# A graph network's softmax loop: every eighth tile of gathered rows taken from SBUF by one-hot products

## The chip, the core and the metric

The kernel runs on one core of one Trainium2 chip. The metric is the device time of one execution in microseconds; before the change it is 2620.83 us (median of 3 runs, 2620.4 to 2622.08). The engines are named as in the profile: TensorE is PE (its weight loads are PEld), VectorE DVE, ScalarE ACT, GpSimd POOL, SyncE SP.

## The reference

Two layers on a graph of 6250 nodes and 100,000 edges, which come sorted by destination. The first layer makes edge messages by matrix products and adds them up by destination; the change does not touch it. The second is an attention over the edges of each source node:

```python
def _L1_gnn_ref(features, edge_index, W, b, a1_w, a1_b, a2_w, a2_b):
    h = features @ W.T + b
    s1 = h @ a1_w + a1_b[0]
    s2 = h @ a2_w + a2_b[0]
    src, dst = edge_index[0], edge_index[1]
    e = s1[src] + s2[dst]
    e = jnp.where(e >= 0, e, NEG_SLOPE * e)
    m = jax.ops.segment_max(e, src, num_segments=n)
    ex = jnp.exp(e - m[src])
    denom = jax.ops.segment_sum(ex, src, num_segments=n)
    att = ex / denom[src]
    return jax.ops.segment_sum(att[:, None] * h[dst], src, num_segments=n)

x = _layernorm(x + _L0_gnn_ref(...), axis=-1)
x = _layernorm(x + _L1_gnn_ref(...), axis=-1)
```

Each edge needs the row `h[dst]` (128 values and two more, a one and the score s2). Fetching these rows is what the change is about.

## The kernel before

**Up to about 1490 us** the kernel sorts the edges by blocks of 122 source nodes (52 blocks) and runs the first layer, 196 groups of 512 edges. Until about 1540 us it normalises, makes `h_sb`, the rows h of all nodes, in SBUF (inside the tile `arena`, block b at column 131 b, node within the block on the partition), and copies them to DRAM (`h_rows`) for the gathers.

**The softmax loop** then runs over 208 groups of four tiles of 128 sorted edges; each block of sources is filled up to whole groups. Within a block the edges keep the order of their destinations, up to a mixing over 512 neighbours, so a tile's destinations lie close together. `sd` and `ss` hold, for each sorted edge, its destination and its source's place in the block.

For each group g the engines do this, each in its own program order, held together by semaphores:

- POOL (`group1`, L578 to L584; `late_group1` for the last groups): waits until step g-5 of PE is done, then issues four indirect DMAs, one per tile, that fetch 128 rows of h from DRAM into `hg[g % 8]` (the tile `room`; a ring of eight groups).
- SP (`sources`): loads the group's source places, spread over the partitions, for the masks.
- PE (`step1`): `rows(g+2)` turns the scores s2 of group g+2 into a row over all partitions (four products, L986; it waits for the gathers of g+2 and for `v_done`, the maximum of g); `back(g)` brings the sources' scores and maxima to the edges (L997); `attend(g-3)` sums the weighted rows by source (L1007). Then `step_done` counts.
- DVE (`step1`): `update(g-5)` adds the sums to the block's output (L1387), `maximum(g)` and the small steps behind it make the running maximum, `edge_*` the scores of group g-2, `members(g+2)` the mask (L1377), `spread(g-2)` the one-hot of the sources (L1462). In the last 48 groups DVE also does the final average and normalisation of finished blocks (`early`).
- ACT (`step1`): `penalty(g+2)` from the mask (L757), the exponentials, and `scale(g-2)`, the four tiles of rows times their weights (L776).

Of the kernel before, what the change touches and what calls it, by code (L numbers as in the profile page):

```python
# [61 lines left out]
CH = -(-T1 // P)  # L62
TS = CH * P * P
# [9 lines left out]
def build(nc, x, x_t, e, src_pg, dst_pg, dst_g, rel_g, fcT, attn, WT, Wn, b, a1, a1b, a2, a2b, out):  # L73
    with ExitStack() as ctx:
# [12 lines left out]
        h_dram = nc.dram_tensor("h_rows", (NX, HROW), F32).ap()  # L87
# [130 lines left out]
        loc_i = y_high[:, 0:CH * P].bitcast(I32)  # L218
        loc_b = hs[:, :, :].rearrange("p a k -> p (a k)")[:, GE:GE + CH * P // 2].bitcast(BF16)
# [10 lines left out]
        both = z_flat[:, 0:CH * P].bitcast(I32)  # L230
        msg_flat = msg[:, :, :, :].rearrange("p s u k -> p (s u k)")
# [33 lines left out]
        def back_of(k):  # L265
            return (EPS_T[:, 0:2 * TG * PARTS3], FP[0][:, 1, 0:2 * TG * PARTS3])[k % 2]

# [81 lines left out]
        win_step = sem("win_step")  # L349
        n_tr = sem("n_tr")  # L350
# [63 lines left out]

        def meet(eng, p):

            eng.sem_inc(pass_end, 1)
            eng.wait_ge(pass_go, p + 1)
            eng.sem_inc(meet_turn, 1)  # L420
# [5 lines left out]
        def _(sp):  # L426
# [9 lines left out]
            for j, (col, bias) in enumerate(((a2, a2b), (a1, a1b))):  # L436
# [14 lines left out]
                         ).then_inc(s_filled, 16)  # L451

# [37 lines left out]
            for c in range(HCHUNKS):  # L490
                sp.wait_ge(n_hb, HC * (c + 1))
                sp.dma_start(h_dram.rearrange("(b p) k -> p b k", p=BN)[0:PMAIN, HC * c:HC * (c + 1), :],
                             h_sb[0:PMAIN, HC * c:HC * (c + 1), 0:HROW]).then_inc(h_out, 16)
                if c == HCHUNKS // 2:
                    sp.wait_ge(s_loc, 1)
                    sp.dma_start(loc_dram.rearrange("g (u r) -> (g u) r", r=P).rearrange("(c p) r -> p c r", p=P),
                                 loc_b.rearrange("p (c r) -> p c r", r=P)).then_inc(loc_out, 16)
            sp.wait_ge(loc_out, 16)
            for k in range(RSLOTS):
                sources(k, k, True)  # L500

            more = group_count(sp)
            for g in range(RSLOTS, G1_LEAST - S1):
                sources(g, g % S1, False)
            with sp.Fori(G1_LEAST - S1, sp.snap(more + (G1_LEAST - S1 + 1)), S1) as i:
                for k in range(S1):
                    sources(i + k, k, False)

# [13 lines left out]
        def _(pool):  # L522
# [9 lines left out]
            pool.wait_ge(s_filled, 16)  # L532
# [36 lines left out]
            for c in range(HCHUNKS):  # L569
                pool.wait_ge(n_hb, HC * (c + 1))  # L570
                pool.dma_start(h_dram.rearrange("(b p) k -> p b k", p=BN)[PMAIN:BN, HC * c:HC * (c + 1), :],
# [6 lines left out]
            def group1(g, k, lead):  # L578
# [3 lines left out]
                for u in range(TG):  # L582
# [3 lines left out]
            def late_group1(g, k):  # L586
# [3 lines left out]
                for u in range(TG):  # L590
# [4 lines left out]
            for k in range(S1):  # L595
                group1(k, k, True)
            for g in range(S1, I1_FIRST):
                group1(g, g % S1, False)
# [16 lines left out]
        def _(act):  # L615
# [125 lines left out]
            def idx(g, k):  # L741
                act.wait_ge(g_in[k], 16 * TG + (g - k - S1) * 8)
# [36 lines left out]
            def step1(g, k, lead, ahead=True):  # L779
# [14 lines left out]
            penalty(1, 1, True)  # L794
            for k in range(S1):
# [21 lines left out]
            for k in range(S1):  # L817
# [3 lines left out]
                step1(tail + k, k, False, k < S1 - 2)  # L821
# [26 lines left out]
        def _(pe):  # L848
# [129 lines left out]
            pe.wait_ge(n_x1, NS)  # L978

            def rows(g, k, lead):  # L980

                pe.wait_ge(g_in[k], 16 * TG + (g - k) * 8)
# [28 lines left out]
            def step1(g, k, lead, ahead=True):  # L1011
# [5 lines left out]
                mm.then_inc(step_done, 1)  # L1017

# [11 lines left out]
            for k in range(S1):  # L1030
                step1(tail + k, k, False, k < S1 - 2)
# [5 lines left out]
        def _(dve):  # L1037
# [158 lines left out]
            dve.wait_ge(s_filled, 16)  # L1196
# [122 lines left out]
            for c in range(HCHUNKS + 1):  # L1319
# [27 lines left out]
                if c == HCHUNKS // 2 - 2:  # L1347
# [4 lines left out]
                    link(v.tensor_scalar(loc_i, loc_i, 255, P - 1, ALU.bitwise_and, ALU.bitwise_xor))  # L1352
                    v.tensor_copy(loc_b, loc_i).then_inc(s_loc, 1)
# [3 lines left out]
            dve.wait_ge(s_loc, 1)  # L1357
            v.tensor_copy(ssf, ss).then_inc(s_ssf, 1)
# [4 lines left out]
            v.tensor_copy(WP[1][:, 0:1], iota_col[:, :])  # L1363
# [8 lines left out]

            def members(g, k, lead):

                dve.wait_ge(loc_in[k % RSLOTS], 16 + (g - k % RSLOTS) * (16 // RSLOTS))
                v.tensor_tensor(mT[:, k % SLOTS, :], loc_row[:, k % RSLOTS, :], WP[1][:, 0:1].to_broadcast([P, GE]),  # L1377
# [88 lines left out]
            def step1(g, k, lead, at, edge_at, ahead=True):  # L1466
# [19 lines left out]
                if prev:  # L1486
                    spread(*prev)

# [42 lines left out]
            with dve.Fori(G1_LEAST - TAIL - S1, dve.snap(more + (G1_LEAST - TAIL - S1 + D1 + 1)), D1) as i:  # L1531
                half = dve.snap(i & (S1 - D1))
                other = dve.snap(S1 - 2 - half)
                for k in range(D1):
                    step1(i + k, k, False, half + k, half + (k - 2) if k >= 2 else other + k)
# [84 lines left out]
```

## Time and profile before

| | |
|---|---|
| Median of 3 runs | 2620.83 us |
| Profiled execution, first to last instruction (span; its time outside the span is not on the page) | 2618.1 us |
| Busy in the span: DVE, PE, POOL, ACT | 86%, 82%, 73%, 66% |
| Softmax gathers: first at, last at | 1540.62 us, 2579.64 us |
| Softmax gathers on POOL | 832, mean about 945 ns, 0.30 us between them |
| TensorE clock granted, mean of the span | 0.885 |

A busy share is an average over the span; the stretches of the two loops are read apart. In a timeline row the first number is the start, the second the duration (of several instructions where "x8" stands), and the brackets hold the engine's idle time before it and what ended it. "issue" means that nothing in the profile was waited for. The granted clock is a share of 2.4 GHz; 0.50 is 1.2 GHz.

### The profile page before, as it was taken

To read this page: it belongs to the slowest core of one execution; us is meant where nothing else is said; L and a number is where in the kernel's file an instruction comes from. 1 tells how busy PE (TensorE), PEld (TensorE's weight loads), DVE (VectorE), ACT (ScalarE), POOL (GpSimd) and SP (SyncE) were. 2 spreads that over 40 slices of the span, in tenths; PEclk is the share of its full clock that TensorE was granted. 3 is DMA by queue.
4 is the path that set the end of the run, shared out by engine and by line. 5 is a ranking of instruction groups with operands and counts; after the bars stand their busy time and mean duration, and the time that the engine had idled before them with its cause. 6 is when DMAs were issued, how large, how long until landed. Compare 5 with 4: busy or idle time off the path is not lost.

```text
span 2618.1 us, 44445 instructions
## 1 busy us (share of the span) xinstructions
PE 2159.8 (82%) x11261; PEld 1538.3 (59%) x11261; DVE 2255.1 (86%) x5754; ACT 1740.7 (66%) x4973; POOL 1919.3 (73%) x1845
## 2 busy tenths in 40 slices
PE   6999999999999999999999846665666666666664
PEld 3566666666666666666666535565656565556554
DVE  9999999999999999999999976666666666677887
ACT  5888888888888888888888644444444444444446
POOL 2487777777777777777777647777777777777773
PEclk8999999999999999999999877777677767777776
DMA  4233333333333333333333233333333333333343
GB/s 133 78 100 104 104 104 103 106 103 102 103 103 105 104 105 105 103 103 102 103 104 104 65 95 81 80 80 80 81 81 80 81 81 82 79 81 79 80 80 80
DMA packets 156600, 244.04 MB, mean 93 GB/s; under 512 B 40836, under 2 KB 84398, under 8 KB 156226
## 3 DMA queue, kind: packets, MB, share of 16 engines
q1 hardware_dynamic: 97730, 132.55, 17.9%
q0 software_dynamic: 58624, 108.72, 17.5%
q8 instruction: 92, 1.51, 0.2%
q14 instruction: 154, 1.26, 0.2%
HBM read 231.99 MB, written 9.12 MB: 92 GB/s over the span
## 4 chain that ended last, share of the span: by engine, by line
DVE 36%; issue 25%; POOL 18%; PE 7%; DMA 6%; DVEq 5%; ACT 1%; POOLq 0%; SPq 0%; ACTq 0%
POOL room L583 17%; DVE y L1231 17%; DVE hs L1239 9%; DMA room<-h_rows,y 5%; DVEq L1211 4%; DVE room L1255 4%; PE FP L986 3%; DVE accT L1215 2%; PE FP L1007 2%; PE AP L1007 1%; DVE z L1224 1%; DMA room<-h_rows,idx 1%; DVE joh L1205 1%; POOL room L591 1%; DVE room L1247 1%
## 5 line engine op out<-in xcount | busy, mean ns | idle before, releaser
L539 POOL DMA_INDIRECT room<-in_x,pk x784 | 920.7, 1174 | 262.5 <-issue 251.0
L583 POOL DMA_INDIRECT room<-h_rows,y x756 | 714.7, 945 | 235.2 <-issue 216.0
L896 PE MATMUL FP<-fc_sb,room 128*128 128x512 f32 x1568 | 832.3, 612 | 2.2 <-issue 2.2
L905 PE MATMUL WP<-at_p,rel_oh 100*128 100x512 f32 x1568 | 803.5, 594 | 0.0
L986 PE MATMUL FP<-ident,room 128*128 128x128 f32 x1664 | 342.7, 370 | 385.9 <-DMA room<-h_rows,y 351.7
L659 ACT ACTIVATE w_sb<-WP 128x512 f32<-128x512 f32 x784 | 464.1, 592 | 225.0 <-PE WP L905 219.7
L986 PEld LDWEIGHTS FP<-ident,room 128*128 128x128 f32 x1664 | 291.0, 263 | 433.3 <-DMA room<-h_rows,y 387.1
L757 ACT ACTIVATE accT<-accT,neg_big 128x512 f32<-128x512 bf16 x208 | 150.0, 722 | 559.6 <-DVE accT L1377 559.6
L905 PEld LDWEIGHTS WP<-at_p,rel_oh 100*128 100x128 f32 x1568 | 297.8, 190 | 376.5 <-issue 376.5
L1224 DVE TENSOR_TENSOR z<-FP,w_sb 128x1024 f32<-128x1024 f32 x392 | 478.6, 1221 | 1.6 <-ACT w_sb L659 1.0
L1231 DVE SCALAR_TENSOR_TENSOR y<-z 128x2048 f32<-128x2048 f32 x196 | 452.4, 2308 | 0.0
L896 PEld LDWEIGHTS FP<-fc_sb,room 128*128 128x128 f32 x1568 | 266.3, 189 | 43.1 <-issue 2.6
L776 ACT ACTIVATE room<-room,pr 128x129 f32<-128x129 f32 x832 | 266.6, 392 | 6.8
L550 POOL DMA_INDIRECT sorted_edges<-runs,spot_i x196 | 190.4, 972 | 90.6 <-issue 60.5
L666 ACT ACTIVATE boh<-arena,rank_pay 128x52 f32<-128x52 bf16 x784 | 239.8, 378 | 0.0
L1239 DVE TENSOR_TENSOR hs<-y 128x1024 f32<-128x1024 f32 x196 | 238.3, 1216 | 0.0
L915 PEld LDWEIGHTS AP<-doh,room 128*128 128x128 f32 x1568 | 190.6, 192 | 54.1 <-DVE room L1255 54.1
L915 PE MATMUL AP<-doh,room 128*128 128x64 f32 x1568 | 211.9, 278 | 6.8 <-DVE accT L1215 3.9
L676 ACT ACTIVATE dot<-iota_row,dloc 128x64 bf16<-128x64 f32 x784 | 206.3, 336 | 0.0
L1387 DVE SCALAR_TENSOR_TENSOR arena<-arena,decay,AP 128x129 f32 x104 | 36.2, 348 | 175.5 <-PE AP L1007 158.9
L1420 DVE CUSTOM_DVE_ANT_0 hs<-accT,FP 128x512 f32<-128x512 f32 x208 | 142.0, 683 | 17.8 <-PE FP L986 11.8
L1387 DVE SCALAR_TENSOR_TENSOR arena<-arena,decay,FP 128x129 f32 x104 | 36.0, 347 | 124.8 <-PE FP L1007 108.2
(246 smaller groups left out, 3181.6 us busy)
## 6 DMA issues: line engine op xcount, KB each, us to landing
room<-in_e SPq DMA_DIRECT2D x196, 256.0 KB, 2.7
rel_sb<-in_rel_g SPq DMA_DIRECT2D x196, 200.0 KB
z<-sorted_sources SPq DMA_DIRECT2D x208, 128.0 KB, 3.0
room<-in_x,pk POOLq DMA_INDIRECT x784
room<-h_rows,y POOLq DMA_INDIRECT x756
sorted_edges<-runs,spot_i POOLq DMA_INDIRECT x196, 2.0
accT<-in_x_t SPq DMA_DIRECT2D x1, 3125.0 KB, 11.2
h_rows<-arena SPq DMA_DIRECT2D x13, 227.5 KB, 2.8
```

The lines of the kernel that those rows point to most:

```text
L539: pool.indirect_dma_start(xg[:, k, u, 0:P], None, x[:, :], bass.IndirectOffsetOnAxis(ap=pk[:, g, u:u + 1], axis=0)).then_inc(xg_in[k], 16)
L583: pool.indirect_dma_start(hg[k][:, u, :], None, h_dram[:, :], bass.IndirectOffsetOnAxis(ap=sd[:, g * TG + u:g * TG + u + 1], axis=0)).then ...
L659: nc.scalar.activation(w_sb[:, u // 2, u % 2, :], WP[u % 2][:, :], ACT.Copy).then_inc(w_copied, 1)
L666: ins = nc.scalar.activation(boh[:, k % 2, u, :], onehot[:, :, bass.ds(g * TG + u, 1)].rearrange("p b o -> p (b o)"), ACT.Identity, bias=0 ...
L776: nc.scalar.activation(hg[k][:, u, 0:P + 1], hg[k][:, u, 0:P + 1], ACT.Identity, bias=0.0, scale=pr[:, k % 2, u:u + 1]).then_inc(h_scaled, 1)
L896: mm = pe.matmul(FP[u // 2][:, u % 2, :], e_sb[:, k, u, :], fc_sb[:, :], start=True, stop=True)
L905: mm = pe.matmul(WP[u % 2][:, :], rel_oh[:, k % 2, u * P:(u + 1) * P], at_p[:, j, :], start=(j == 0), stop=(j == 1))
L915: pe.matmul(AP_[:, 0:W], msg[:, k % 2, u, :], doh[:, k % 2, u, :], start=(u == 0), stop=False)
L986: mm = pe.matmul(rows_of(k)[:, u * P:(u + 1) * P], hg[k][:, u, P + 1:P + 2].to_broadcast([P, P]), ident[:, :], start=True, stop=True)
L1224: v.tensor_tensor(z[:, h, :, :], FP[h][:, :, :], w_sb[:, h, :, :], ALU.mult).then_inc(z_done, 1)
L1231: v.scalar_tensor_tensor(y[:, :, :, :], z[:, :, :, :], SLOPE0, z[:, :, :, :], ALU.mult, ALU.max).then_inc(y_done, 1)
L1239: v.tensor_tensor(hs[:, :, :], y_all[:, :, 0:D4 // 2], y_all[:, :, D4 // 2:D4], ALU.add).then_inc(hs_done, 1)
```

## The change

Of every second group from group 9 on (odd g, `is_near`), the fourth tile is no longer gathered. Its rows come from `h_sb`, which still lies in SBUF. For each such tile a base block is worked out from the destination of its first edge, and five consecutive blocks (610 nodes) from there are searched: SP loads the tile's 128 edge records into 122 partitions (`near_records`), DVE shifts the destination out of them (`near_shift`), ACT makes five one-hot tiles of 122x128 (`near_onehot`), PE multiplies each with the block's rows and adds the five products up in PSUM (`near_gather`), and DVE adds them, with a tile of stored rows, into the ring (`near_add`). The stored rows (`far_dram`) are for edges whose destination lies outside the five blocks. A counted loop before the steps fetches them on POOL and writes them to DRAM by SP: its count is 1 if no edge of all 128 candidate tiles is outside, otherwise 128. SP loads one such tile per changed group (`far_row`), the tile of zeros where the count is 1.

The parts of the diff that matter (names from the new file):

```diff
+NEAR_W = 5
+NEAR_LOW = 32
+NEAR_FIRST = 9
+NEAR_PER = 2
+NEAR_N = CH * P // (NEAR_PER * TG)
...
+        near_p = WP[1][:, 0:HROW]
+        def is_near(g):
+            return g % NEAR_PER == NEAR_PER - 1 and g >= NEAR_FIRST
...
     # SP
+            n_trips = trip_count(sp)
+            sp.sem_inc(far_put, 16)
+            with sp.Fori(0, n_trips) as j:
+                sp.wait_ge(far_landed, j * 16 + 16)
+                sp.dma_start(far_dram[bass.ds(j * P + P, P), :], far_got).then_inc(far_put, 16)
+                sp.wait_ge(far_put, j * 16 + 32)
...
+            def near_records(g):
+                    sp.wait_ge(near_shifted, g - NEAR_FIRST)
+                sp.dma_start(near_raw[0:BN, :], ...)
+            def far_row(g):
+                r = sp.value_load(far_off[0:1, bass.ds(g, 1)], ...)
+                    sp.wait_ge(near_added, g - NEAR_FIRST)
+                sp.dma_start(far_rows, far_dram[bass.ds(r, P), :]).then_inc(far_loaded, 16)
...
     # POOL
-                for u in range(TG):
+                for u in range(TG - is_near(g)):
                     pool.indirect_dma_start(hg[k][:, u, :], None, h_dram[:, :], ...)
...
+                if k == 1:
+                    n_trips = trip_count(pool)
+                    with pool.Fori(0, n_trips) as j:
+                        pool.wait_ge(far_picked, j + 1)
+                        pool.indirect_dma_start(far_got, None, h_dram[:, :], ...).then_inc(far_landed, 16)
...
     # ACT
+            def near_onehot(g, k):
+                act.wait_ge(near_shifted, near_count(g))
+                for w in range(NEAR_W):
+                    ins = nc.scalar.activation(near_gap[0:BN, w, :], near_dst[0:BN, :], ACT.Abs, bias=...)
+                    act.wait_ge(near_done, g - NEAR_FIRST)
+                nc.scalar.activation(near_oh[0:BN, :, :], near_gap[0:BN, :, :], ACT.Relu, bias=1.0,
+                                     scale=-1.0).then_inc(near_hot, NEAR_PER)
+            def step1(g, k, lead, ahead=True, near=True):
+                if near and is_near(k + 5 + (0 if lead else 2 * S1)):
+                    near_onehot(g + 5, k)
...
     # PE
             def rows(g, k, lead):
+                if not lead and is_near(k + 2 * S1):
+                    pe.wait_ge(near_added, near_count(g))
...
+            def near_gather(g):
+                r = pe.value_load(near_off[0:1, bass.ds(g, 1)], ...)
+                pe.wait_ge(near_hot, near_count(g))
+                    pe.wait_ge(near_added, g - NEAR_FIRST)
+                for w in range(NEAR_W):
+                    mm = pe.matmul(near_p, near_oh[0:BN, w, :], arena[0:BN, bass.ds(r + w * HX, HROW)],
+                                   start=(w == 0), stop=(w == NEAR_W - 1))
+                mm.then_inc(near_done, NEAR_PER)
...
                 mm.then_inc(step_done, 1)
+                if near and is_near(k + 4 + (0 if lead else 2 * S1)):
+                    near_gather(g + 4)
...
     # DVE
+            def near_shift(g):
+                dve.wait_ge(near_loaded, near_count(g) * (16 // NEAR_PER))
+                v.tensor_scalar(near_dst[0:BN, :], near_raw[0:BN, :], 8, None,
+                                ALU.arith_shift_right).then_inc(near_shifted, NEAR_PER)
+            def near_add(g, at):
+                dve.wait_ge(near_done, near_count(g))
+                dve.wait_ge(far_loaded, near_count(g) * (16 // NEAR_PER))
+                dve.wait_ge(step_done, g - 3)
+                v.tensor_tensor(hg_all[:, bass.ds(at, 1), TG - 1, :]..., near_p, far_rows,
+                                ALU.add).then_inc(near_added, NEAR_PER)
...
                 if prev:
                     spread(*prev)
+                if near > 1 and is_near(k + 6 + (0 if lead else 2 * S1)):
+                    near_shift(g + 6)
+                if near and is_near(k + 3 + (0 if lead else 2 * S1)):
+                    near_add(g + 3, (at + 3) % S1 if near_slot is None else near_slot)
```

Before the first step DVE works out, for all 128 candidate tiles at once, the base blocks, the one-hot offsets, the rows outside and the loop's count: 21 instructions, most of 128 elements a partition and one of 640, with two small products on PE between them. PE, ACT, POOL (after the gathers of groups 0 and 1) and SP wait for the count (`s_trips`). The column `iota_col` moves from one PSUM bank to the other, which frees the bank for `near_p`; two small DMAs clear the zero rows early on.

On POOL, in the gathers of the softmax loop from the first group on, the order of before:

```order
L583 DMA room<-h_rows,y 128x130 x32
L583 DMA room<-h_rows,y 128x130 [waits step_done]
L583 DMA room<-h_rows,y 128x130 x3
L583 DMA room<-h_rows,y 128x130 [waits step_done]
L583 DMA room<-h_rows,y 128x130 x3
```

and of the changed kernel (`w_sb` there is the tile that the counted loop fills):

```order
L671 DMA room<-h_rows,y 128x130 x8
L462 TENSOR_LOAD room [waits rel_in1]
...
L690 DMA w_sb<-h_rows,room 128x130 [waits rel_absd]
...
L671 DMA room<-h_rows,y 128x130 x24
L671 DMA room<-h_rows,y 128x130 [waits step_done]
L671 DMA room<-h_rows,y 128x130 x3
L671 DMA room<-h_rows,y 128x130 [waits step_done]
L671 DMA room<-h_rows,y 128x130 x2
```

The counted loop now stands between group 1 and group 2, and from group 9 on every second group has three gathers.

On PE, at the end of an odd step and the start of the next one in the changed kernel (`z_done` stands for `near_hot`, `hs_done` for `near_added`, `rel_abs` holds the blocks' columns, WP is `near_p`):

```order
L1129 MATMUL AP<-room,z 128x129 [waits st_ready,h_scaled,spots_ready]
L1129 MATMUL AP<-room,z 128x129 x3
L1135 TENSOR_LOAD rel_abs
L1135 ISA x2
L1140 ISA [waits hs_done,z_done]
L1140 MATMUL WP<-arena,w_sb 128x130
L1140 ISA
L1140 MATMUL WP<-arena,w_sb 128x130
...
L1108 MATMUL FP<-ident,room 128x128 [waits v_done,g_in2]
```

Between the last product of `attend` and the first of the next `rows` there are now five products (two of them shown) and the load of a register; before, the one followed the other.

On DVE, at the end of an even step and the start of the next in the changed kernel (`y_done` stands for `near_done`, `e_in2` for `far_loaded`):

```order
L1544 TENSOR_TENSOR accT<-z,WP 128x512 [waits loc_in2]
L1629 TENSOR_TENSOR w_sb<-WP,y 128x512
L1646 TENSOR_TENSOR room<-WP,w_sb 128x130 [waits e_in2,step_done,y_done]
L1549 TENSOR_LOAD blk_i
L1549 ISA x2
L1554 ISA [waits st_ready,decay_ready,step_done]
L1554 SCALAR_TENSOR_TENSOR arena<-arena,decay,AP 128x129
```

The addition L1646 stands between `spread` (L1629) and the register load of the next `update`; nothing stood there before.

## Rows read from the trace of the kernel before

**Rows 1.** The page: span, and busy time of each engine (share, instructions).
```profile
span 2618.1 us, 44445 instructions
...
PE 2159.8 (82%) x11261; PEld 1538.3 (59%) x11261; DVE 2255.1 (86%) x5754; ACT 1740.7 (66%) x4973; POOL 1919.3 (73%) x1845
```
**Rows 2.** Stretches: length, PE, PEld, DVE, ACT, POOL busy, clock, DMA, GB/s.
```profile
1600.00:2340.00 740.00, 473.73 (x2956) 434.32 (x2957) 489.05 (x2517) 340.69 (x1192) 559.26 (x594) 0.75 0.36 81
2340.00:2580.00 240.00, 155.98 (x960) 142.66 (x960) 194.96 (x1015) 112.30 (x395) 181.79 (x192) 0.73 0.37 78
```
**Rows 3.** The page, costliest groups: busy, mean ns, idle before, releaser.
```profile
L583 POOL DMA_INDIRECT room<-h_rows,y x756 | 714.7, 945 | 235.2 <-issue 216.0
```
**Rows 4.** Timeline of POOL: the first and the last gather of the loop.
```profile
1540.62 1.04 POOL L583 DMA_INDIRECT room<-h_rows,y  x1 [5.05 <-issue]
...
2579.64 0.94 POOL L591 DMA_INDIRECT room<-h_rows,idx  x1 [0.30 <-issue]
```
**Rows 5.** Waits, 1800 to 2340 us: total us, times, longest.
```profile
PE FP L986 <- DMA room<-h_rows,y: 191.9, 100, 3.9
...
DVE arena L1387 <- PE AP L1007: 93.4, 39, 4.6
```
**Rows 6.** Chain that ended last, 2500 to 2618 us: start, us, what.
```profile
2509.60 4.61 DMA room<-h_rows,idx
...
2519.60 2.48 DMA room<-h_rows,idx
```
**Rows 7.** Timeline of DVE: the set-up's last instruction; one step's ends.
```profile
1540.11 0.38 DVE L1370 CAST room<-accT 128x248 bf16<-128x248 f32 x1
...
2006.85 0.35 DVE L1387 SCALAR_TENSOR_TENSOR arena<-arena,decay,AP 128x129 f32 x1 [3.49 <-PE AP L1007]
...
2009.45 0.68 DVE L1462 TENSOR_TENSOR z<-WP,y 128x512 f32<-128x512 f32 x1
```
**Rows 8.** DVE by line: ns minimum/median/maximum, first and last start, shapes.
```profile
L1519 DVE TENSOR_SCALAR arena<-arena,rstd,nmr x18: 331/344/457, 2575.2 to 2608.6; 122x128 f32<-122x128 f32 x18
...
L1382 DVEq TENSOR_LOAD <-blk_i x208: 298/304/1165, 1571.1 to 2600.6; - x104
...
L1387 DVE SCALAR_TENSOR_TENSOR arena<-arena,decay,AP x104: 333/349/353, 1576.2 to 2601.0; 128x129 f32 x104
```
**Rows 9.** ACT by line, the same columns.
```profile
L776 ACT ACTIVATE room<-room,pr x832: 385/388/406, 1563.8 to 2596.9; 128x129 f32<-128x129 f32 x167
...
L757 ACT ACTIVATE accT<-accT,neg_big x208: 707/722/723, 1541.9 to 2584.1; 128x512 f32<-128x512 bf16 x104
```
**Rows 10.** Timeline of PE: one slow burst and one fast one.
```profile
1702.73 2.08 PE L986 MATMUL FP<-ident,room 128*128 128x128 f32 x8 [3.45 <-DMA room<-h_rows,y]
...
1704.75 2.07 PE L1007 MATMUL AP<-room,w_sb 128*128 128x129 f32 x8
...
1727.08 1.16 PE L986 MATMUL FP<-ident,room 128*128 128x128 f32 x8 [0.77 <-DMA room<-h_rows,y]
...
1728.18 1.14 PE L1007 MATMUL FP<-room,hs 128*128 128x129 f32 x8
```
**Rows 11.** The page, DMA issues: KB each, us to landing.
```profile
z<-sorted_sources SPq DMA_DIRECT2D x208, 128.0 KB, 3.0
```
**Rows 12.** Stretches of 1 us within the two bursts; columns as rows 2.
```profile
1703.00:1704.00 1.00, 1.00 (x6) 1.00 (x7) 0.00 (x0) 0.97 (x5) 0.91 (x1) 0.50 0.39 92
1728.00:1729.00 1.00, 1.00 (x14) 0.99 (x13) 1.00 (x8) 0.00 (x0) 0.95 (x1) 1.00 0.35 67
```
**Rows 13.** POOL's gathers by line, columns as rows 8: first loop, second loop.
```profile
L539 POOL DMA_INDIRECT room<-in_x,pk x784: 940/947/3082, 40.1 to 1476.2; - x196
...
L583 POOL DMA_INDIRECT room<-h_rows,y x756: 940/944/1077, 1540.6 to 2484.5; - x189
```
**Rows 14.** Timeline of POOL and DVE in the first loop, about 1473 us.
```profile
1472.76 1.86 POOL L539 DMA_INDIRECT room<-in_x,pk  x1 [0.30 <-issue]
1473.72 0.28 DVE L1205 TENSOR_TENSOR joh<-iota_row,rank_pay 128x128 f32<-128x128 f32 x1
```

More of the change, by code:

```diff
@@ L413, in group_count, with landed, trip_count @@
             return eng.value_load(more_groups[0:1, 0:1], min_val=0, max_val=G1 - G1_LEAST)
+        def landed(g, k):
+            return 16 * TG + (g - k) * (6 if is_near(k + 2 * S1) else 8)
+        def trip_count(eng):
+            eng.wait_ge(s_trips, 1)
+            return eng.value_load(trips[0:1, 0:1], min_val=1, max_val=NEAR_N)
         def meet(eng, p):
@@ L589, in late_group1 @@
                 pool.sem_inc(pool_turn, 1)
-                for u in range(TG):
+                for u in range(TG - is_near(k + 2 * S1)):
                     pool.indirect_dma_start(hg[k][:, u, :], None, h_dram[:, :], bass.IndirectOffsetOnAxis(
@@ L794, in _ @@
             penalty(1, 1, True)
+            n_trips = trip_count(act)
+            with act.Fori(0, n_trips) as j:
+                act.wait_ge(far_put, j * 16 + 16)
+                nc.scalar.activation(far_col[:, :], far_idx[:, bass.ds(j, 1)], ACT.Copy).then_inc(far_picked, 1)
             for k in range(S1):
@@ L1009, in attend, with step1 @@
                 return mm
[L1011 removed]
+            def near_gather(g):
+                r = pe.value_load(near_off[0:1, bass.ds(g, 1)], min_val=0, max_val=(NS - NEAR_W) * HX)
+                pe.wait_ge(near_hot, near_count(g))
+                if not isinstance(g, int) or g > NEAR_FIRST:
+                    pe.wait_ge(near_added, g - NEAR_FIRST)
[3 more added lines that the diff above has]
+                mm.then_inc(near_done, NEAR_PER)
+            def step1(g, k, lead, ahead=True, near=True):
                 if ahead:
@@ L1534, in _ @@
                 for k in range(D1):
-                    step1(i + k, k, False, half + k, half + (k - 2) if k >= 2 else other + k)
+                    step1(i + k, k, False, half + k, half + (k - 2) if k >= 2 else other + k, True, 2,
+                          half + 3 if k == 0 else other - 1)
             for j in range(TAIL):
                 k = j % S1
-                step1(tail + j, k, False, k, (k - 2) % S1, j < TAIL - 2)
+                step1(tail + j, k, False, k, (k - 2) % S1, j < TAIL - 2, (j + 3 < TAIL) + (j + 6 < TAIL))
                 if j >= 1:
```

128 lines of the change are left out of this document (113 added, 15 removed).

## The prediction

> **What bounds the kernel now.** I read the totals first, then the stretches, then GpSimd's gathers, then who waits for whom. Over the whole span VectorE (DVE, 86%) and TensorE (PE, 82%) look busier than GpSimd (POOL, 73%) [rows 1]. That is an average over two loops with different limits, and the change lies in the second. There the stretch 1600 to 2340 us has POOL 559.3 of 740 us, DVE 489.1, PE 473.7, ACT 340.7 at a granted clock of 0.75; the stretch 2340 to 2580, where DVE also does the early normalisation, has DVE 195.0 of 240, POOL 181.8 [rows 2]. POOL's 76% is in truth 100%: one gather takes 945 ns, and its idle time is put down almost wholly to "issue" [rows 3], that is, to no wait for another engine. The first gather starts at 1540.62 and the last at 2579.64 [rows 4]: 1039.02 us over 831 intervals is 1.250 us from gather to gather, four to a group, 5.00 us a group, 10.00 a pair, through all 208 groups. PE on the other side waits for the rows to land: 191.9 us in 540, and DVE waits for PE [rows 5]. So the gathers set the pace, and everybody else has slack. A group's rows land 2.5 us after its last gather, at times 4.6 [rows 6]; the ring of eight slots covers that.
>
> **What goes.** Groups 9, 11, ... 207 issue three gathers for four: 100 gathers of 832. On POOL's line that is 100 x 1.250 = 125.0 us. A pair of groups then needs 7 x 1.250 = 8.75 us of POOL.
>
> **What comes on POOL.** The counted loop runs once or 128 times, by whether any row of the 128 candidate tiles lies outside its five blocks. That depends on the data alone. I sorted the edges of the reference's inputs (its default seed) as the kernel does: the largest distance from a tile's base is 595, the five blocks reach 610, so no row is outside, and the loop runs once. Its single gather costs 1.25. It stands behind the eight gathers of groups 0 and 1, which end at 1540.62 + 8 x 1.25 = 1550.6. Its release is a chain that starts when DVE ends the old set-up at 1540.11 + 0.38 = 1540.5 [rows 7]: 21 DVE instructions, 14 of them of 128 elements at 0.34 each (the row of 122x128 elements) [rows 8], one of 640 at 1.0 (0.38 for 248, scaled) [rows 7], six small ones at 0.2, an estimate, two trips to PE of some 0.5 each that lie partly under DVE's work: 4.8 + 1.0 + 1.2 + 1.0 = 8.0, so 1548.5. Then register loads on SP and ACT one after the other (0.30 each by DVE's row [rows 8], 0.5 with what follows them, an estimate) and a copy of 0.2: about 1549.7. POOL arrives at 1550.6 and pays its own register load, 0.5. Sum: +1.8 us. If the chain is half as long again it ends at 1554, and the term is +5; below, +1.25.
>
> **What comes on the others, per pair of groups.**
> - ACT: five absolute values of 122x128 at 0.39 and one Relu of 640 columns, 0.72 x 640/512 = 0.90 [rows 9]: 2.85. ACT has 340.7/740 x 10.0 = 4.60 a pair [rows 2], so 7.45 of 8.75. They stand at the head of a step, where ACT idles now until DVE's membership mask, and the one-hot has a step and more before PE needs it. Cost zero; without that cover, up to 8.75 - 7.45 would still be left.
> - DVE: a shift of 122x128, 0.34, and the addition of PSUM to the stored far rows, 0.35 by the row of a 128x129 PSUM read [rows 8]: 0.69. DVE has 489.1/740 x 10.0 = 6.61 a pair in the long stretch, 195.0/240 x 10.0 = 8.12 in the last [rows 2].
> - PE: five products of 122x128 by 130 columns, each two passes as the x8 for four products shows. At full clock eight passes take 1.14, at half 2.07 [rows 10]: 1.43 or 2.59 for the ten. PE has 473.7/740 x 10.0 = 6.40 a pair now.
> - SP and DMA: 62 KB of records and 66 KB of stored rows for 66 KB of gather. The 16 DMA engines are busy 0.36 [rows 2], a load of 128 KB lands in 3.0 us [rows 11], and both are asked for two steps ahead, 8.7 us. Cost zero, even at the 4.6 of the slow landing.
>
> DMA: Bandwidth & Descriptors in the Trainium skill (Issuing engines are not separate DMA queues) speaks against the whole idea: all issuers share the 16 engines, and another issuer saves only the issuing time. By that rule the change would bring next to nothing where transfers bound; here the DMA share of 0.36 says that the issuing time is what bounds, so the sum stays.
>
> **The new waits.** The addition stands at the end of an even DVE step and waits for PE's five products, which follow an odd PE step. Behind it on DVE wait the next step's register load (0.30 [rows 8]), the update and the maximum, and for the maximum waits PE's step after next. PE's rows of an odd group wait for the addition too, but they waited already for a maximum that comes later on DVE, so that wait is nothing new. With DVE at 3.3 us a step (2006.85 to 2010.13 [rows 7]) and PE at full clock (2.24 for rows, row sums and attention, 1727.08 to 1729.32 [rows 10]), DVE ends its even step 3.3 after PE's even step, the products end at 2.24 + 1.43 = 3.7, the addition at 4.1, the register load adds about 0.25 beyond it, and the odd step with the shift ends at 8.0: below 8.75. At half clock (4.09, 1702.73 to 1706.82) the products end at 6.7 and the odd step at 11.0. So all hangs on the clock. It is half speed in the burst after 3.45 us of idle PE and full in the one after 0.77 [rows 10, 12]. A pair of 8.75 with 2 x 2.24 + 1.43 = 5.9 of work at full clock leaves 2.8 of idle in two or three pieces, against 3.45 in one piece today. I take mostly full clock, with a half-speed burst here and there that the ring (some 3 us of slack) largely swallows: 0.1 us a pair in the 76 pairs before the last stretch, +8; bounds 0 and 0.75 (the slow pair 11.0 in a third of them), +57.
> In the last 24 pairs DVE needs 8.12 + 0.69 + 0.25 = 9.06, over 8.75, and some hand-overs: I take 9.3, +0.55 x 24 = +13; bounds 0.3 and 1.25 (no gain left at all), +7 and +30.
>
> **Sum**, against the profiled span of 2618.1: -125.0 + 1.8 + 8 + 13 = -102.2, so 2515.9. The page gives the span alone; the median of the runs, 2620.83, lies 2.7 above it and I carry that over: **2519 us**. Best ends: -125 + 1.25 + 0 + 7 gives 2504; even with no loss in the last stretch it is 2497. Bad ends together: -125 + 5 + 57 + 30 = -33, 2588.
>
> **Rivals.**
> 1. *The addition's wait sets the pace.* PE falls to half clock in every second pair and DVE, held in order behind the addition, makes 11.0 there and 8.75 otherwise: 9.9 a pair, next to nothing gained in the 76, and 9.9 for 10 in the 24 too: 2610; with a third of the pairs slow it is 9.5, a gain of 50 less 2: 2573. For it: DVE and PE would both be at 85 to 90% of the pair. Against: PE idle gaps get shorter, not longer.
> 2. *The clock stays low, the end on the other side.* PE's own work at half clock is 2 x 4.09 + 2.59 = 10.8 a pair, over today's 10.0; with the addition in the chain 11.0: 100 x 1.0 + 2 = +102, **2723 us**, slower. It decides from a mean clock at which 5.9/clock passes 10.0, 0.59. Against: a PE that bounds never idles, and then the rows show full clock.
> 3. *The counted loop runs 128 times.* A gather, its landing of 2.5, a store and hand-overs of 1.25 + 2.5 + 2.8 + 0.9 = 7.4 each, one after another, while PE waits for the first far row: 127 x 7.4 = +940, 3460 us. Only if the inputs timed are others than those I sorted.
> 4. *A gather gets longer.* In the first loop gathers last 947 ns at the median but up to 3082 [rows 13], and one of 1.86 lies over a DVE comparison of two SBUF operands at 1473.72 [rows 14]. If each of the 100 new shifts did that to one gather, 100 x 0.91 = +91: 2610. Against: in the second loop, under other forms of DVE's work, the longest is 1077 [rows 13].
>
> To 4: GPSIMD Engine Reference in the Trainium skill (1. Specifications) says that GpSimd shares SBUF interfaces with VectorE and names two SBUF inputs or a two-port mode as what contends. The addition reads PSUM and one SBUF tile, the shift one SBUF tile; by that rule the addition costs no gather anything, and the shift only if it runs in such a mode, which no row here shows.
>
> **How the numbers follow.** Forecast (gathers pace, DVE in the last stretch) 0.72; rival 1 0.16, rival 4 0.04, rival 2 0.05, rival 3 0.03. The range goes from 2497 (no loss anywhere) to 2585, which takes in the milder half of rival 1 and nearly the bad ends. A measurement of this kernel tells about 0.2%, 5 us, from no change. Faster by more: 0.72 + 0.15 of rival 1 + 0.03 = 0.90; within: 0.02; slower: 0.08.
>
> **What would show it.** Right: about 733 gathers into the tile rows and the trip, still 1.25 us apart, POOL's idle still "issue", the last one near 2478 (1540.6 + 732 x 1.250 + 22); the two stretches with DVE near 83% and over 95%; PE's granted clock above 0.85 in the long one. The set-up: the gap on POOL after the eighth gather under 1 us. Wrong: POOL idle released by PE, so that gathers come late; the addition's idle time before it large and put down to the products; a clock at or under 0.75; gathers of 1.9 us; more than one trip.

## The result, and the profile after

The changed kernel takes **2537.01 us** (median of 4 runs, 2536.4 to 2539.03) against 2621.45 for the kernel before in runs beside it: ratio 0.968, 95% interval [0.9668, 0.9691]. The gain is 84 us where the prediction's central value had 102; the time lies 18 us above that value and inside the range. The profiled span falls by 83.0 us.

The page of the changed kernel, span, busy times and three groups (line, engine, operation; busy us, mean ns | idle before, releaser), against [rows 1, 3]:

```profile
span 2535.1 us, 49366 instructions
...
PE 2173.4 (86%) x12265; PEld 1562.1 (62%) x12266; DVE 2299.6 (91%) x5975; ACT 1950.8 (77%) x5574; POOL 1824.8 (72%) x1746
...
L671 POOL DMA_INDIRECT room<-h_rows,y x666 | 628.9, 944 | 220.5 <-issue 184.9
...
L884 ACT ACTIVATE w_sb<-boh 122x640 f32<-122x640 bf16 x100 | 73.6, 736 | 111.3 <-PE WP L1140 108.4
L878 ACT ACTIVATE boh<-w_sb,accT 122x128 bf16<-122x128 int32 x500 | 155.4, 386 | 0.0
```

A gather still takes 944 ns; on ACT an absolute value lasts 0.386 us and the Relu 0.736. The two stretches (length, PE, PEld, DVE, ACT, POOL busy, clock, DMA, GB/s), against [rows 2]; the second one is where DVE also does the early normalisation:

```profile
1600.00:2260.00 660.00, 472.58 (x3777) 443.42 (x3777) 528.92 (x2713) 502.82 (x1665) 498.82 (x529) 0.90 0.44 100
2300.00:2440.00 140.00, 99.21 (x670) 91.16 (x670) 116.68 (x616) 91.30 (x304) 88.77 (x95) 0.83 0.39 83
```

POOL has 498.8 of 660 in the first (the same 76% as before: it is full) and 88.8 of 140 in the second, 63%: there it waits. The timeline of POOL shows the counted loop's single gather (L690) and the last gather (L679), against [rows 4]:

```profile
1550.20 0.94 POOL L671 DMA_INDIRECT room<-h_rows,y  x1 [0.30 <-issue]
1551.56 0.94 POOL L690 DMA_INDIRECT w_sb<-h_rows,room  x1 [0.42 <-issue]
1552.81 0.94 POOL L671 DMA_INDIRECT room<-h_rows,y  x1 [0.30 <-issue]
...
2485.80 0.95 POOL L679 DMA_INDIRECT room<-h_rows,idx  x1 [0.30 <-issue]
```

One trip, 0.12 us beyond its own 1.25, and the last gather at 2485.80 instead of 2579.64. From there to the end of the span it is 49.3 us; before it was 38.5. So the work behind the last gather takes 10.8 us longer, and that much of the gain is lost again.

What ended the idle time from 1700 to 2260 (total us, times, longest), against [rows 5]:

```profile
PE FP L1108 <- DMA room<-h_rows,y: 157.8, 103, 3.4
POOL room L671 <- issue: 123.1, 404, 0.3
...
DVE room L1646 <- issue: 40.9, 39, 3.3
DVE arena L1554 <- PE FP L1129: 31.7, 26, 3.0
```

PE still waits for rows to land, as before, and the addition (L1646) has 40.9 us of idle time ahead of it. The profile puts this down to "issue", but it is a wait for the products: in the timelines of PE and DVE the addition starts 0.10 us after they end (2017.14 + 1.28 = 2018.42), and 40 of its 42 waits over 0.1 us from 1700 to 2260 end so:

```profile
2017.14 1.28 PE L1140 MATMUL WP<-arena,w_sb 122*128 x10
```
```profile
2018.52 0.29 DVE L1646 TENSOR_TENSOR room<-WP,w_sb 128x130 f32<-128x130 f32 x1 [0.77 <-issue]
```

None of it reaches POOL. By the starts of all 733 gathers, between gathers there are 1.249 us all through the long stretch; hold-ups beyond 1.25 add up to 0.8 us before 2260, and to 30.2 us from 2260 on. Between 2300 and 2480 the mean distance is 1.50. What ended the idle time from 2300 to 2480:

```profile
PE FP L1108 <- DVE vmax L1587: 51.0, 27, 3.3
...
DVE arena L1554 <- ACT decay L859: 25.6, 32, 1.1
...
POOL room L671 <- PE AP L1129: 14.6, 7, 2.8
POOL room L679 <- PE AP L1129: 14.2, 7, 2.8
```

POOL waits for a step of PE, PE for a maximum of DVE. So DVE sets the pace there, though it is busy only 116.68 of 140, 83%. Its timeline shows where the rest is: one step's end and the next step's first instruction, and a second one with the addition in it:

```profile
2413.47 0.15 DVE L1702 TENSOR_SCALAR rstd<-arena 122x1 f32<-122x1 f32 x1
2413.66 0.16 DVE L1703 RECIPROCAL rstd<-rstd 122x1 f32<-122x1 f32 x1
2414.60 0.35 DVE L1554 SCALAR_TENSOR_TENSOR arena<-arena,decay,FP 128x129 f32 x1 [0.78 <-ACT decay L859]
...
2418.05 0.28 DVE L1646 TENSOR_TENSOR room<-WP,w_sb 128x130 f32<-128x130 f32 x1
...
2418.95 0.16 DVE L1703 RECIPROCAL rstd<-rstd 122x1 f32<-122x1 f32 x1
2419.88 0.35 DVE L1554 SCALAR_TENSOR_TENSOR arena<-arena,decay,AP 128x129 f32 x1 [0.77 <-ACT decay L859]
```

The addition waits for nothing. But each step has a gap of 0.78 ahead of the update L1554. The profile puts it down to `decay` of ACT; e1 below closes the gap without touching `decay`. What fills it are DVE's own instructions for the block's register, L1549, between 2413 and 2415 (ns, first and last start; shorter instructions of the sequencer follow them):

```profile
L1549 DVEq TENSOR_LOAD <-blk_i x1: 305/305/305, 2413.7 to 2413.7; - x1
L1549 DVEq FUSED_REGOPS  x1: 190/190/190, 2414.1 to 2414.1; - x1
```

The load starts when the reciprocal has started (2413.66), and the update cannot be issued before it is through. A pair of steps then takes 10.54 us (2324.94 to 2367.11 for four pairs, in the starts of the update): 8.78 busy (116.68/140 x 10.54), 1.56 in two such gaps, 0.2 in hand-overs. The kernel before has the same gap:

```profile
2558.94 0.16 DVE L1516 RECIPROCAL rstd<-rstd 122x1 f32<-122x1 f32 x1
2559.89 0.35 DVE L1387 SCALAR_TENSOR_TENSOR arena<-arena,decay,AP 128x129 f32 x1 [0.78 <-issue]
```

### The profile page after: what moved, and what is told of

Its sections match the earlier page's. It is cut to its first block and busy times, and to the rows that moved or that the text cites. A ratio compares the mean times of both kernels' runs of the same rounds, so it can differ in the third digit from the quotient of the medians.

```text
span 2535.1 us, 49366 instructions
## 1 busy us (share of the span) xinstructions
PE 2173.4 (86%) x12265; PEld 1562.1 (62%) x12266; DVE 2299.6 (91%) x5975; ACT 1950.8 (77%) x5574; POOL 1824.8 (72%) x1746
## 5 line engine op out<-in xcount | busy, mean ns | idle before, releaser
L671 POOL DMA_INDIRECT room<-h_rows,y x666 | 628.9, 944 | 220.5 <-issue 184.9
L1108 PE MATMUL FP<-ident,room 128*128 128x128 f32 x1664 | 278.2, 319 | 277.3 <-DMA room<-h_rows,y 213.9
L1108 PEld LDWEIGHTS FP<-ident,room 128*128 128x128 f32 x1664 | 238.0, 220 | 312.9 <-DMA room<-h_rows,y 246.0
L884 ACT ACTIVATE w_sb<-boh 122x640 f32<-122x640 bf16 x100 | 73.6, 736 | 111.3 <-PE WP L1140 108.4
L878 ACT ACTIVATE boh<-w_sb,accT 122x128 bf16<-122x128 int32 x500 | 155.4, 386 | 0.0
```

The lines of the kernel that those rows point to most:

```text
L671: pool.indirect_dma_start(hg[k][:, u, :], None, h_dram[:, :], bass.IndirectOffsetOnAxis(ap=sd[:, g * TG + u:g * TG + u + 1], axis=0)).then ...
L1108: mm = pe.matmul(rows_of(k)[:, u * P:(u + 1) * P], hg[k][:, u, P + 1:P + 2].to_broadcast([P, P]), ident[:, :], start=True, stop=True)
```

## The experiments

Two theories were to be tried: that the register load, exposed twice in a pair, is what the last stretch lost (e1, e2, e3, e8, e7, e6), and that the addition's wait for PE is harmless because PE's own work has to exceed POOL's before it matters (e4, e9, e10). Ratios are against the kernel before, run beside each on the same chip.

**e1_load_ahead.** In the last 48 groups DVE loads the register for the next update before the early normalisation instead of behind it; nothing else differs from the changed kernel.

```diff
             for j in range(TAIL):
-                step1(tail + j, ..., (j + 3 < TAIL) + (j + 6 < TAIL))
+                step1(tail + j, ..., (j + 3 < TAIL) + (j + 6 < TAIL), None, r_next)
+                r_next = block_at(tail + (j + 1 - LAG))
```

> The changed kernel; in the last 48 groups DVE loads the register for the next step's update before the early normalisation of a block, not behind it. Theory (register load): in the changed kernel a pair of groups in the last stretch takes 10.5 us on DVE, of which 1.56 is idle before the two updates, 0.78 each, while the register load stands exposed behind the early work; DVE sets the pace there and gathers wait. Then the gap falls from 0.78 to some 0.25, a pair to about 9.5, and the time by 24 x 1.05 = 25, to about 2512 (2505 to 2522). Rival (products): the last stretch waits for PE's five products through the addition; then nothing changes, 2537.

Measured 2508.53 us (2506.32 to 2510.34), ratio 0.9566 [0.955, 0.9582]: 28.5 less than the changed kernel. Its DVE at the same place, and the stretch 2300 to 2440:

```profile
2412.12 0.16 DVE L1706 RECIPROCAL rstd<-rstd 122x1 f32<-122x1 f32 x1
2412.35 0.35 DVE L1557 SCALAR_TENSOR_TENSOR arena<-arena,decay,AP 128x129 f32 x1
```
```profile
2300.00:2440.00 140.00, 102.91 (x773) 94.56 (x772) 134.57 (x711) 105.18 (x357) 103.74 (x111) 0.89 0.47 96
```

The gap is gone, DVE is busy 96%, and POOL is back at 74% of the stretch; gathers are held up 3.3 us in all from 2260 on instead of 30.2. The register load is the cause of this gain. The last gather of e1, in a span of 2508.4:

```profile
2461.02 0.94 POOL L679 DMA_INDIRECT room<-h_rows,idx  x1 [0.30 <-issue]
```

From there to the end it is 47.4 us, still 8.9 more than before. So 3.3 + 8.9 = 12.2 us of loss stay in the last stretch, where DVE still needs 9.1 us a pair (starts of the update, 2300 to 2440) for POOL's 8.75.

**e2_before_load_ahead.** The same edit in the kernel before.

> The kernel before, with the same register load ahead of the early normalisation in the last 48 groups, and no other change. Theory (register load): there too DVE makes a pair in the last stretch in 10.2 us, a little over the 10.0 of eight gathers; with the load ahead the gathers set the pace to the end: 5 to 12 us less, 2610 to 2616. Rival (what the prediction said of the kernel before): the gathers set the pace through all 208 groups already, no change, 2621.

Measured 2621.6 us (2619.36 to 2622.26), ratio 0.9999 [0.9989, 1.0008]: nothing. The same gap costs no time where gathers at 10.0 us a pair set the pace. The part of the theory by which DVE already bounded the last stretch of the kernel before falls, the rival holds. DVE was at the limit all the same: its updates from 2300 to 2440 come 10.1 us a pair in the kernel before.

**e3_cut.** The new path only for groups 9 to 165; from group 166 on all four tiles are gathered.

```diff
+        NEAR_END = 166
...
-                for u in range(TG - is_near(g)):
+                for u in range(TG - (is_near(g) and not is_cut(g))):
```

> The changed kernel with the new path for groups 9 to 165 alone: the 21 changed groups from 167 on gather their fourth tile again. Theory (DVE bounds the last stretch): the change brings nothing there; without it a pair falls from 10.56 to the 10.24 that the kernel before shows, 21 x 0.32 = 7 less, about 2530. Rival 1 (addition waits for products in the last stretch): the pair falls to 10.0, 12 less, 2525. The prediction's size (9.3 a pair with the change, 10.0 without): 15 more, 2552.

Measured 2527.78 us (2526.15 to 2528.17), ratio 0.9641 [0.9625, 0.9657], 9.2 less than the changed kernel, with intervals that do not meet. In those 42 groups the change as it stands does not merely fail to gain its 21 x 1.25 = 26 us, it costs 9. The prediction's size (15 more) is out. The time lies between the theory's 7 less and the rival's 12 less and does not tell the two apart; e1 does.

**e8_cut_load_ahead.** e3 and e1 together.

> e3 and e1 together: the new path only up to group 165, so that the last 42 groups gather four rows each, and the register load ahead of the early normalisation. Theory (once the load is hidden, the change pays in the last stretch too): POOL needs 10.0 there instead of 8.75 to 9.3, so this is slower than e1 by 21 x (10.0 - 9.15) = 18 less some 2 to 6 that the end gets back: 2520 to 2527, and hardly faster than e3 (2527.8), since there gathers set the pace to the end. Rival (the addition, the products and their hand-overs cost the last stretch what the gathers save, whatever the load): the same as e1, 2505 to 2512.

Measured 2523.47 us (2522.41 to 2524.92), ratio 0.9627 [0.9612, 0.9641]: 14.9 more than e1, again with intervals apart. Once the load is hidden, the change pays in the last stretch too, as the theory said: 14.9 of the 26 us that 21 gathers are worth. The rest is about the 12.2 us of loss that stay in e1.

**e7_order.** The register load stays where it was; the maximum that the reciprocal needs is issued at the head of the early normalisation instead of directly ahead of the reciprocal.

```diff
             def early(i, g):
+                if i < EARLY:
+                    dve.wait_ge(st_ready, g - LAG + 1)
+                    steps[0] += 1
+                    v.tensor_scalar(rstd[:, i:i + 1], o_sb[:, i, P:P + 1], 1.0e-30, None, ALU.max).then_inc(dve_step, 1)
...
-                    dve.wait_ge(st_ready, g - LAG + 1)
-                    link(v.tensor_scalar(rstd[:, i:i + 1], o_sb[:, i, P:P + 1], 1.0e-30, None, ALU.max))
+                    dve.wait_ge(dve_step, steps[0])
```

> The changed kernel with the order of e6 alone, the register load left where it is, between the small linked instructions and the update. Theory (what costs 0.78 us twice in a pair is the register load, because DVE's sequencer has nothing running behind which the load could lie): only the hand-over of 0.1 to 0.2 a pair goes, the gap of 0.78 ahead of the update stays, 2532 to 2536. Rival (the linked hand-overs cost the time, the load shows only as a remainder): the gap shrinks and the time comes near that of e1, 2508 to 2515.

Measured 2517.76 us (2516.13 to 2518.77), ratio 0.9605 [0.959, 0.962]: 19.3 less than the changed kernel, so the theory's 2532 to 2536 is missed. The rival's 2508 to 2515 is missed too, by 3 us, though most of its gain is there. The timeline of DVE, and the register's load (L1549) from 2411 to 2413:

```profile
2411.84 0.33 DVE L1702 SCALAR_TENSOR_TENSOR arena<-arena,rstd 122x128 f32<-122x128 f32 x1
2412.10 0.15 DVE L1706 RECIPROCAL rstd<-rstd 122x1 f32<-122x1 f32 x1
2412.63 0.35 DVE L1554 SCALAR_TENSOR_TENSOR arena<-arena,decay,FP 128x129 f32 x1 [0.38 <-issue]
```
```profile
L1549 DVEq TENSOR_LOAD <-blk_i x1: 301/301/301, 2411.8 to 2411.8; - x1
```

The load now starts at 2411.8, before the 0.33 us instruction ahead of the reciprocal, and half of it lies under that work: the gap is 0.38. So the load is the cost, as e1 shows, but in these two traces how much of it shows depends on the last instruction ahead of it that waits: where that is the reciprocal, waiting for the instruction just before it, the load starts only with the reciprocal. Per pair this saves 2 x 0.40 in the gaps and some 0.2 in the hand-over that is gone; the pair takes 9.5.

**e6_load_ahead_order.** Both edits, e1 and e7.

> As e1_load_ahead, and the maximum that the reciprocal of the early normalisation needs is issued at the head of that part instead of directly ahead of the reciprocal, so that the reciprocal finds it done. If DVE still sets the pace of the last stretch after e1 (pairs of 9.0 to 9.3 against POOL's 8.75, and some 3 us of gathers held up), one hidden hand-over of about 0.1 to 0.2 us in 24 pairs gives 2504 to 2507. Rival: after e1 the gathers set the pace again, and the time is that of e1, 2508.5 within 1.5.

Measured **2503.36 us** (2501.26 to 2504.35, 5 runs), ratio 0.9548 [0.9535, 0.9561]: the shortest time of this study, just under the 2504 to 2507 expected. It lies 5.2 under e1, but the interval of e1 reaches 0.955, so the step from e1 to e6 is likely and not settled.

**e4_double, e9_triple, e10_quad.** The five products of each changed tile are made two, three and four times over. The sum in PSUM starts anew each time, so the rows are the same.

```diff
-                for w in range(NEAR_W):
+                for w in 2 * list(range(NEAR_W)):
                     mm = pe.matmul(near_p, ...
```

> The changed kernel with PE's five products of each changed group made twice (the second set overwrites the first with the same values). It asks how far the addition's wait is from setting the pace in the long stretch. In the trace the five products take about 2.2 us. Theory (chain): DVE is held in order behind the addition: odd PE step 2.24, products 4.4, addition 0.3, register load 0.8, DVE step 3.0 make 10.7 a pair for 8.75, so 76 x 2 + 24 x 1.8 = about +190, near 2725, and DVE's idle before the addition is put down to the products. Rival (only PE's own work counts): PE needs 8.9 to 9.5 a pair, +15 to +75, 2550 to 2610, and POOL's gaps are put down to PE without idle on DVE. No effect at all: 2537, the products have a spare 2 us a pair.

> The five products of a changed tile are made three times over, 15 products of two passes. e4 showed 20 passes in 2.40 us at full clock, so 30 take 3.6. Theory (PE's own work is what has to fit, and the clock rises with it): 2 x 2.24 + 3.6 = 8.1 a pair, below POOL's 8.75, so the long stretch stays at 1.25 us from gather to gather and the time within 2537 to 2548. Rival (the prediction's first rival, the chain through the addition): DVE waited 71.7 us for it already in e4's long stretch, 0.95 a pair; 1.2 more a pair finds some 0.4 to 0.8 of other idle time on DVE, so the pair grows by 0.4 to 0.8 in 76 pairs: 2570 to 2600, with PE not busy all the time.

> The products four times over, 40 passes, 4.8 us at full clock. Theory (PE's own work): 2 x 2.24 + 4.8 = 9.3 a pair, 0.55 over 8.75, so 76 x 0.55 = +42 and as much again for the 24 pairs only if they are not held by DVE at 10.56 already: 2575 to 2590, PE at full clock and nearly always busy. Rival (the chain through the addition): 2.4 a pair beyond e4, less 0.4 to 0.8 absorbed: +1.6 to 2.0 in 76 pairs and some of it in the last 24: 2660 to 2720, with PE idle 1 to 2 us a pair. If the clock falls to half instead, PE needs 2 x 4.09 + 9.6 = 17.8 a pair: over 3200.

Measured: e4 2540.06 us (2539.43 to 2541.5), ratio 0.969 [0.9674, 0.9706]; e9 2542.21 (2541.65 to 2547.47), 0.9704 [0.9688, 0.972]; e10 2566.96 (2565.76 to 2568.9), 0.9791 [0.9774, 0.9807]. The long stretch in e4, in e9 and in e10:

```profile
1600.00:2260.00 660.00, 520.34 (x4531) 493.19 (x4531) 525.92 (x2712) 501.38 (x1658) 499.02 (x528) 0.97 0.46 100
```
```profile
1600.00:2260.00 660.00, 582.54 (x5280) 559.04 (x5279) 527.05 (x2718) 502.58 (x1659) 498.78 (x530) 1.00 0.43 100
```
```profile
1600.00:2260.00 660.00, 642.21 (x5883) 625.18 (x5883) 511.84 (x2645) 489.33 (x1618) 486.63 (x516) 1.00 0.42 98
```

With twice and three times the products POOL is as full as with one set (499 of 660) and a gather follows the last by 1.25 us. e4 was expected to take longer by both of its theories; the third case, no effect, came nearest. Both sizes are wrong, since they took ten products at a mixed clock (4.4 us) where they take 2.4 at the full one. Only with four sets does the pair grow. PE is busy 97%, and its own timeline shows a pair of steps with hardly a pause; behind it stand the addition in DVE's timeline and two waits from 1700 to 2260 (total us, times, longest):

```profile
2001.05 4.64 PE L1140 MATMUL WP<-arena,w_sb 122*128 x40
2005.54 1.05 PE L1108 MATMUL FP<-ident,room 128*128 128x128 f32 x8
...
2006.53 1.14 PE L1129 MATMUL FP<-room,hs 128*128 128x129 f32 x8
2007.83 1.13 PE L1108 MATMUL FP<-ident,room 128*128 128x128 f32 x8 [0.16 <-DVE vmax L1587]
...
2009.88 4.65 PE L1140 MATMUL WP<-arena,w_sb 122*128 x40
```
```profile
2005.79 0.29 DVE L1646 TENSOR_TENSOR room<-WP,w_sb 128x130 f32<-128x130 f32 x1 [1.38 <-issue]
```
```profile
DVE room L1646 <- issue: 78.7, 57, 1.5
...
PE FP L1108 <- DVE vmax L1587: 14.8, 62, 0.7
```

The products begin again after 8.83 us; over the long stretch the distance of the gathers rises to about 1.28 and the pair to 9.0, 0.2 over POOL's 8.75. PE's own work in the pair shown is 2.13 (2005.54 to 2007.67) + 2.05 (2007.83 to 2009.88) + 4.49 (2005.54 less 2001.05) = 8.67, which alone would still fit. The rest is PE's wait for DVE's maximum, 0.16 here and 14.8/62 = 0.24 on average, once in every pair. This maximum stands behind the addition: 2.05 for PE's odd step, 4.65 for the products, 0.10 to the addition and 2.04 from there to the next odd step (2005.79 to 2007.83) make a loop of 8.84. So at four sets the chain through the addition does close, beside a PE that is nearly full, and the run does not part the two. e9 came out as its theory said (2537 to 2548), and its rival falls (2570 to 2600). For e10 both sizes are out: the theory's 9.3 a pair (2575 to 2590) was too high by some 10 us, the chain's 2660 to 2720 by 90. DVE's waits ahead of the addition from 1700 to 2260 grew meanwhile from 40.9 us (changed kernel) to 78.7 (e10); in e4 and e9 (60.5 and 66.4) that had no effect on the pace.

**e5_trips.** The count of the counted loop is set to 128 whatever the data.

```diff
-v.tensor_scalar(trips[:, :], far_n[:, :], float(NEAR_N - 1), 1.0, ALU.mult, ALU.add)
+v.tensor_scalar(trips[:, :], far_n[:, :], 0.0, float(NEAR_N), ALU.mult, ALU.add)
```

> The count of the counted loop is set to 128 whatever the data; nothing else differs. The prediction's third rival priced the loop at 7.4 us a trip (gather 1.25, landing 2.5, store 2.8, hand-overs 0.9), one after another: 127 x 7.4 = +940, so about 3480 us (3350 to 3600), with PE waiting all that time for the first stored row. If the store's landing overlaps the next gather's set-up, 5 us a trip: 3170. If the loop is off the path, the time stays near 2537.

Measured 3367.28 us (one run): (3367.28 - 2537.01)/127 = 6.54 us a trip against 7.4. The starts of the first and the last trip in its trace, 1552.9 and 2382.8, give the same. Two trips on POOL, and the time to landing of their gather and of their store (us, minimum, median, maximum):

```profile
2001.27 0.94 POOL L690 DMA_INDIRECT w_sb<-h_rows,room  x1 [5.89 <-issue]
2007.96 0.94 POOL L690 DMA_INDIRECT w_sb<-h_rows,room  x1 [5.76 <-ACT room L908]
```
```profile
DMA to landing us min/median/max: 3.5/3.5/3.8
```
```profile
DMA to landing us min/median/max: 1.6/1.6/2.0
```

Gather and landing 3.5 (taken: 3.75), store 1.6 (taken: 2.8), hand-overs 1.4 (taken: 0.9). The mechanism was right, the store was priced too high. The changed kernel, with one trip, does not pay any of this.

## Why the prediction was right, and where it was not

| Term | Predicted | Measured |
|---|---|---|
| 100 gathers fewer | -125.0 | 1.249 apart: -124.9 |
| Set-up and trip | +1.8 | 2.61 from the eighth gather to the first of group 2, not 1.25: +1.4; first gather 0.6 later |
| Hold-ups in the long stretch | +8 (0 to 57) | +0.8 |
| Last 24 pairs | +13 (7 to 30) | 30.2 held up, 10.8 more after the last gather: +41 |
| Sum | -102.2 | -83.0 (span) |

The measured terms add up to -81.1; the 1.9 left is hold-ups of the same kind that the kernel before had itself (0.3 us before 2260, 1.5 after).

That the time lies inside the range is in part luck: the last stretch was allowed +30 and took 41, and the room that was left was meant for a slow clock and a late set-up.

**Gathers set the pace: right.** POOL's idle time stayed "issue" in the long stretch, one gather to the next 1.249, so that each gather left out was worth its full 1.25 there. The data kept the loop at one trip, as sorted. The first gather of all lies between 1541.0 and 1543.5 in these runs whatever the edit behind it, so the 0.6 is spread.

**The step that failed: "In the last 24 pairs DVE needs 8.12 + 0.69 + 0.25 = 9.06 ... I take 9.3".** Its busy part was right: 8.81 predicted, 8.78 measured. The 0.25 for the register load was taken once, for the changed step alone, and the idle rest of DVE in the kernel before was taken for slack. It was not: of 1.88 us of idle DVE a pair in the last stretch [rows 2], 1.56 was two exposed register loads, marked "issue". 8.81 + 1.56 = 10.37, and 0.2 of hand-overs, is about the measured 10.54. This is also more than the 10.0 of before, so that the bound "no gain left at all, +30" was no bound: by e3, the change cost 9 there. With 10.4 in that term the sum would have been 24 x 1.65 = +40, and the time 2546, or 2538 with the other term at its measured size. That DVE bounds the last stretch was right; the sign "over 95% busy" was wrong, for the same reason (83%; it is 96% in e1, where the load is hidden). With the load hidden the loss left is 12.2, near the +13 of the sum: the term had DVE's work right and left out the exposed loads. That the steps fall behind the gathers by what the ring allows, so that 10.8 of the 41 came only after the last gather, was not thought of.

Perfetto Trace Analysis in the Trainium skill (DVE / Act Engine Instruction) lets a waiting instruction stand in a queue of its own while the sequencer goes on to decode the next. By that rule the load would have lain beside the reciprocal's wait. The trace differs: the load starts at 2413.7 in the changed kernel, with the reciprocal at 2413.66, and at 2411.8 in e7, 0.3 ahead of it, where the reciprocal waits for nothing recent. The measurement decides; what holds the sequencer there no run shows.

**The chain through the addition (rival 1): no effect, and priced wrong.** It was given 0.16 and a term of +8 in the sum; 0.8 was measured. The mean clock was as forecast, 0.90 in the long stretch. But half speed was no rarity: of the 151 bursts of L1108 from 1600 to 2260, 38 run wholly or partly at half speed, about one in every second pair; of the 750 products only 15 do. The products of one changed tile, and a half-speed burst after 3.18 us of idle PE, in PE's timeline of the changed kernel:

```profile
2005.76 1.28 PE L1140 MATMUL WP<-arena,w_sb 122*128 x10
2010.22 2.08 PE L1108 MATMUL FP<-ident,room 128*128 128x128 f32 x8 [3.18 <-DMA room<-h_rows,y]
```

The ring swallows the late update that follows. The prediction's 11.0 for a slow pair put a whole step of DVE, 3.3 us and more, behind the addition. By e10 only the way from the addition to the maximum, 2.04, lies in the loop. An odd step and products at half clock (4.09 and 2.59 in the prediction) would then make 4.09 + 2.59 + 0.10 + 2.04 = 8.8 a pair, an estimate from these rows, hardly over POOL's 8.75. That PE's work at full clock, 2 x 2.24 + 1.28 = 5.8 a pair, leaves room is shown by e9: PE is busy 582.54/660 x 8.75 = 7.7 a pair there, and the gathers keep their pace.

**Rival 2 (a low clock): fell.** More work raised the clock: 0.75 before [rows 2], 0.90 after, 0.97 in e4, 1.00 in e9. **Rival 3:** the price was near (6.54 a trip for 7.4), the condition did not hold. **Rival 4 (longer gathers): fell.** The longest gather of the loop is 1044 ns with 100 shifts and 100 additions beside them:

```profile
L671 POOL DMA_INDIRECT room<-h_rows,y x666: 938/944/1044, 1541.2 to 2385.9; - x167
```

GPSIMD Engine Reference in the Trainium skill (1. Specifications) names DVE instructions with two SBUF inputs or in a two-port mode as what contends with GpSimd. By that rule the addition, with one input in PSUM, costs no gather anything; the trace agrees with its 1044 ns, and the shift costs none either.

**Smaller sizes.** ACT has 502.8/660 x 8.75 = 6.67 a pair (forecast 7.45). The Relu takes 0.74, not 0.90, and the five absolute values overlap: together they keep ACT busy for 155.4/100 = 1.55, not 1.95. DVE has 80% of the long stretch (forecast 83%). DVE's set-up took 6.5 us for 8.0: its instructions of 128 elements take 0.23 to 0.44.

## What to carry to other kernels

Busy time is not what an in-order engine needs: before work is added to one, add up its idle pieces by what stands next to them. An idle time marked "issue" that returns at the same line and length in every step was a sequencer's own work here (a register load, 0.78 us): it cost nothing while another engine set the pace (e2), and counted in full as soon as that engine was made faster (e1). "issue" alone does not say so, for the addition's wait for the products carries the same mark, in varying lengths; look at what ended just before.
A scalar that is known early should be loaded a step ahead, and no instruction that waits for its direct forerunner should stand last before it.

## What the runs showed of the hardware that was not expected

- More PE work made PE faster: with the products once, twice and three times the granted clock of the long stretch is 0.90, 0.97 and 1.00, and the ten products that e9 adds to each changed tile cost 5.2 us in 2537, near what the runs can tell. More work left PE less idle time: of some 150 bursts of L1108 in that stretch 38 run wholly or partly at half speed with the products once, 12 with them twice, one with them three times.
- A releaser can mislead: the gap that the register load fills is put down to `decay` of ACT in the changed kernel, and to "issue" in the kernel before.
- A register load can be hidden in more than one way: loaded a step ahead its gap goes from 0.78 us to nothing, and moving one 0.15 us instruction, on which the last one ahead of it waits, away from there halves the gap to 0.38.
